# Scan groups taken in pairs in a selective-scan kernel: one multiply, one scan and one product for two groups

## The diff under test

Two groups form a pair. The two DX results of a pair go to two neighbouring PSUM banks, and one multiply by B covers both. One scan of 1010 columns runs over 498 columns, 14 columns of zeros and 498 columns. One product by C covers both. DX now has four banks, which hold two pairs, and DT has one bank in place of two. Decay and state become two buffers of a pair each. The spreads on PE and the exponentials on ACT still go group by group. The semaphore of the scan counts pairs. Two steps of the projection (dt_hi, dx_hi and their low parts) move two groups later, some steps of the first and last slot by one.

```diff
-        decay = [sb(f"decay{k}", [128, PER_TILE, LENGTH]) for k in range(4)]
-        state = [sb(f"state{k}", [128, TOK]) for k in range(4)]
+        decay = [sb(f"decay{k}", [128, 2, BANK]) for k in range(2)]
+        state = [sb(f"state{k}", [128, 2, BANK]) for k in range(2)]
...
-        DT, DX, NSUM, POST, PRE = 0, 2, 5, 6, 7
+        def pair_flat(k):
+            at = (DX + 2 * (k % 2)) * BANK
+            return psum[:, at:at + LONG]
+
+        def pair_rows(k):
+            at = (DX + 2 * (k % 2)) * BANK
+            return psum[:, at:at + 2 * BANK].rearrange("p (g n) -> p g n", g=2)[:, :, 0:TOK]
+
+        def twice(a):
+            return a.unsqueeze(1).to_broadcast([128, 2, TOK])
+
+        DT, DX, NSUM, POST, PRE = 0, 1, 5, 6, 7
...
# POOL
-                for i in range(GROUPS):
-                    pool.wait_ge(scan_done, 16 * h + i + 1)
-                    if not (early(h, 1) and i < 8):
-                        pool.wait_ge(nsum_done, 4 * h + i // 4 - 1)
-                    nc.gpsimd.tensor_tensor(hc[i % 8][:], state[i % 4][:], C[par][:], ALU.mult).then_inc(hc_done, 1)
+                for k in range(PAIRS):
+                    pool.wait_ge(scan_done, PAIRS * h + k + 1)
+                    if not (early(h, 1) and k < 4):
+                        pool.wait_ge(nsum_done, 4 * h + k // 2 - 1)
+                    nc.gpsimd.tensor_tensor(hc_pair[k % 4], state[k % 2][:, :, 0:TOK], twice(C[par][:]), ALU.mult).then_inc(hc_done, 1)
...
# ACT
                 for i in range(GROUPS):
                     act.wait_ge(rep_dt, 16 * h + i + 1)
-                    if not (early(h, 1) and i < 4):
-                        act.wait_ge(scan_done, 16 * h + i - 3)
-                    nc.scalar.activation(decay[i % 4][:, :, 1:LENGTH],
-                                         bank(DT + i % 2).rearrange("p (b t) -> p b t", b=PER_TILE)[:, :, 1:LENGTH],
+                    if i % 2 == 0 and not (early(h, 1) and i < 4):
+                        act.wait_ge(scan_done, PAIRS * h + i // 2 - 1)
+                    nc.scalar.activation(decay[i // 2 % 2][:, i % 2, 0:TOK].rearrange("p (b t) -> p b t", b=PER_TILE)[:, :, 1:LENGTH],
+                                         bank(DT).rearrange("p (b t) -> p b t", b=PER_TILE)[:, :, 1:LENGTH],
                                          ACT.Exp, scale=acol[:, layer, group(i):group(i) + 1]).then_inc(exp_done, 1)
...
# DVE
-                def drive(i):
-                    dve.wait_ge(rep_dx, 16 * h + i + 1)
-                    nc.vector.tensor_tensor(bank(DX + (i + par) % 3), bank(DX + (i + par) % 3), B[par][:], ALU.mult).then_inc(b_done, 1)
+                def drive(k):
+                    dve.wait_ge(rep_dx, GROUPS * h + 2 * k + 2)
+                    nc.vector.tensor_tensor(pair_rows(k), pair_rows(k), twice(B[par][:]), ALU.mult).then_inc(b_done, 1)
...
-                for i in range(GROUPS):
-                    if i + 1 < GROUPS:
-                        drive(i + 1)
+                for k in range(PAIRS):
+                    if k + 1 < PAIRS:
+                        drive(k + 1)
...
-                    dve.wait_ge(exp_done, 16 * h + i + 1)
-                    dve.wait_ge(b_done, 16 * h + i + 1)
-                    if not (early(h, 1) and i < 4):
-                        dve.wait_ge(hc_done, 16 * h + i - 3)
-                    nc.vector.tensor_tensor_scan(state[i % 4][:], decay[i % 4][:].rearrange("p b t -> p (b t)"),
-                                                 bank(DX + (i + par) % 3), 0.0, ALU.mult, ALU.add).then_inc(scan_done, 1)
+                    dve.wait_ge(exp_done, GROUPS * h + 2 * k + 2)
+                    dve.wait_ge(b_done, PAIRS * h + k + 1)
+                    if not (early(h, 1) and k < 2):
+                        dve.wait_ge(hc_done, PAIRS * h + k - 1)
+                    nc.vector.tensor_tensor_scan(state[k % 2][:].rearrange("p g n -> p (g n)")[:, 0:LONG],
+                                                 decay[k % 2][:].rearrange("p g n -> p (g n)")[:, 0:LONG],
+                                                 pair_flat(k), 0.0, ALU.mult, ALU.add).then_inc(scan_done, 1)
...
# PE
-                    if not (early(h, 1) and i < 2):
-                        pe.wait_ge(exp_done, 16 * h + i - 1)
-                    nc.tensor.matmul(bank(DT + i % 2), spreadr[:, g % 8, :], S_dt[par][:, g // 8, :], start=True,
+                    if not (early(h, 1) and i == 0):
+                        pe.wait_ge(exp_done, GROUPS * h + i)
+                    nc.tensor.matmul(bank(DT), spreadr[:, g % 8, :], S_dt[par][:, g // 8, :], start=True,
                                      stop=True).then_inc(rep_dt, 1)
-                    if not (early(h, 1) and i < 3):
-                        pe.wait_ge(scan_done, 16 * h + (i - 2 if i >= 3 else ((-1, 0, -2), (-2, -1, 0))[par][i]))
-                    nc.tensor.matmul(bank(DX + (i + par) % 3), spreadr[:, g % 8, :], S_dx[par][:, g // 8, :], start=True,
+                    if i % 2 == 0 and not (early(h, 1) and i < 4):
+                        pe.wait_ge(scan_done, PAIRS * h + i // 2 - 1)
+                    nc.tensor.matmul(bank(DX + 2 * (i // 2 % 2) + i % 2), spreadr[:, g % 8, :], S_dx[par][:, g // 8, :], start=True,
                                      stop=True).then_inc(rep_dx, 1)
```

More of the change, by code:

```diff
@@ L15 @@
 GCH = CHANNELS // GROUPS
+PAIRS = GROUPS // 2
 BANK = 512
+LONG = BANK + TOK
 CHUNK = 125
@@ L93, in audio_tower @@
         S_dx = [sb(f"S_dx{p}", [128, 2, TOK], f32r) for p in range(2)]
-        decay = [sb(f"decay{k}", [128, PER_TILE, LENGTH]) for k in range(4)]
-        state = [sb(f"state{k}", [128, TOK]) for k in range(4)]
+        decay = [sb(f"decay{k}", [128, 2, BANK]) for k in range(2)]
+        state = [sb(f"state{k}", [128, 2, BANK]) for k in range(2)]
         hc_all = sb("hc_all", [128, 8 * TOK])
         hc = [hc_all[:, k * TOK:(k + 1) * TOK] for k in range(8)]
+        hc_pair = [hc_all[:, 2 * k * TOK:2 * (k + 1) * TOK].rearrange("p (g n) -> p g n", g=2) for k in range(4)]
         cen_w = sb("cen_w", [128, 128])
@@ L258, in project @@
                 return dict(wdt=o, z=o + 1, abs=o + 2, wb=o + 3, exp=o + 3, b=o + 3, ln=o + 4, dt=o + 4, wc=o + 5, c=o + 5,
-                            dx=o + 5, dt_hi=o + 6, dt_lo=o + 6, dx_hi=o + 7, dx_lo=o + 7)
+                            dx=o + 5, dt_hi=o + 8, dt_lo=o + 8, dx_hi=o + 9, dx_lo=o + 9)
             at = dict(sum0=8, sum1=12, sum2=1, sum3=4, relu=5, diag=7, lin=9, lin_b=10, dec=11, resid=12,
@@ L271, in place @@
                 at.update(diag=0, tok=None, h=None, cenm=None, cen=None, sq=None, var=None, lnv=None, rstd=None, normal=0,
-                          **project(2))
+                          **project(3))
             if second or before_last:
@@ L281, in place @@
             if last:
-                at.update(sum3=2, relu=3, diag=5, lin=6, lin_b=7, dec=8, resid=9, r_cenm=10, r_cen=10, r_sq=11, r_var=12, r_ln=13,
-                          r_rstd=14, r_xn=14, r_trh=11, r_htok=12, r_logit=None, r_pexp=None, r_trx=None, r_staged=None,
+                at.update(sum3=2, relu=3, diag=5, lin=7, lin_b=8, dec=9, resid=10, r_cenm=11, r_cen=11, r_sq=12, r_var=13, r_ln=14,
+                          r_rstd=15, r_xn=15, r_trh=12, r_htok=13, r_logit=None, r_pexp=None, r_trx=None, r_staged=None,
                           r_chain={}, scatters=(5, 7, 9, 11))
@@ L289, in audio_tower @@
         PARAM_DMAS = 15
-        CONSTS = 4 + 3 + 3 + LAYERS * 3
+        CONSTS = 5 + 3 + 3 + LAYERS * 3
         @block.sync
@@ L411, in slot @@
                 pool.wait_ge(c_ready, h + 1)
-                for i in range(GROUPS):
-                    pool.wait_ge(scan_done, 16 * h + i + 1)
-                    if not (early(h, 1) and i < 8):
-                        pool.wait_ge(nsum_done, 4 * h + i // 4 - 1)
-                    nc.gpsimd.tensor_tensor(hc[i % 8][:], state[i % 4][:], C[par][:], ALU.mult).then_inc(hc_done, 1)
-                    if route[2] is not None and i in at["scatters"]:
-                        scatter(route[2], scatter_half(h, layer), at["scatters"].index(i))
+                scatters = [i // 2 for i in at["scatters"]]
+                for k in range(PAIRS):
[3 more added lines that the diff above has]
+                    nc.gpsimd.tensor_tensor(hc_pair[k % 4], state[k % 2][:, :, 0:TOK], twice(C[par][:]), ALU.mult).then_inc(hc_done, 1)
+                    if route[2] is not None and k in scatters:
+                        scatter(route[2], scatter_half(h, layer), scatters.index(k))
             run_slots(pool, slot)
@@ L489, in b_rows @@
                 if not early(x, 2):
-                    act.wait_ge(b_done, 16 * (x - 1))
+                    act.wait_ge(b_done, PAIRS * (x - 1))
                 nc.scalar.activation(B[par][:], bank(PRE), ACT.Identity, bias=bbr(layer)).then_inc(b_ready, 1)
@@ L495, in c_rows @@
                 if not early(x, 2):
-                    act.wait_ge(hc_done, 16 * (x - 1))
```

(67 more changed lines are left out.)

## The program it belongs to

```python
y = x
for i in range(NL):                     # NL = 2 layers, D = 128 channels, N = 16 states
    dt = softplus(einsum('bld,de->ble', y, Wdt[i]) + bdt[i])
    Bm = einsum('bld,dn->bln', y, WB[i]) + bB[i]
    Cm = einsum('bld,dn->bln', y, WC[i]) + bC[i]
    a = exp(dt[..., None] * A[i])
    b = (dt * y)[..., None] * Bm[:, :, None, :]
    h = linear_scan(a, b)               # h[t] = a[t] * h[t-1] + b[t], along the tokens
    out = einsum('bldn,bln->bld', h, Cm) + D_skip[i] * y
    y = einsum('bld,de->ble', relu(out), Wlin[i]) + blin[i]
return einsum('bld,do->blo', y, Wdec) + bdec
```

## The kernel as it stood

| | before |
|---|---|
| time, median of 3 | 856.63 us (856.4 to 858.06) |
| span of the profiled execution | 853.7 us |
| PE busy | 609.9 us (71%) |
| DVE busy | 676.6 us (79%) |
| ACT busy | 401.8 us (47%) |
| POOL busy | 530.5 us (62%) |
| multiplies by B on DVE (L890) | 256, 170.2 us, mean 667 ns |
| scans on DVE (L911) | 256, 300.9 us, mean 1178 ns |
| C products on POOL (L416) | 256, 340.2 us, mean 1335 ns |

### One profiled run, no edit

How to read it: one execution, slowest core, us unless ns; L and a number is a source line. 1 busy time by engine, 2 the same in 40 slices (tenths; PEclk the granted TensorE clock), 3 DMA queues, 4 the chain that set the end, 5 groups by cost and what they waited for, 6 DMA issues and landing times. The chain is left out here.

```text
span 853.7 us, 12759 instructions
## 1 busy us (share of the span) xinstructions
PE 609.9 (71%) x2846; PEld 339.3 (40%) x2846; DVE 676.6 (79%) x1284; ACT 401.8 (47%) x810; POOL 530.5 (62%) x522
## 2 busy tenths in 40 slices
PE   4568778777686877878687777858599779997000
PEld 1133233333233333333333233323289779997000
DVE  1299999899989989998998999799847647775212
ACT  1455465655553555555354554534256446664000
POOL 0067767666775677677567767857765667776220
PEclk9878888988976988797788876869869999999555
DMA  8510221020211202021110202020022222211332
GB/s 261 146 33 16 48 49 29 20 48 1 58 37 27 46 16 58 0 57 33 30 41 19 60 2 57 13 51 7 19 63 64 68 68 67 62 58 37 99 103 86
DMA packets 45750, 43.92 MB, mean 51 GB/s; under 512 B 10799, under 2 KB 43172, under 8 KB 45462
## 3 DMA queue, kind: packets, MB, share of 16 engines
q1 hardware_dynamic: 33542, 32.22, 15.1%
q0 software_dynamic: 8128, 9.31, 3.9%
q10 hardware_dynamic: 4048, 2.04, 0.8%
HBM read 15.90 MB, written 11.75 MB: 32 GB/s over the span
## 5 line engine op out<-in xcount | busy, mean ns | idle before, releaser
L416 POOL TENSOR_TENSOR hc_all<-state,C 128x498 f32<-128x498 f32 x256 | 340.2, 1335 | 198.2 <-DVE state L911 191.3
L911 DVE TENSOR_TENSOR_SCAN state<-decay,psum 128x498 f32<-128x498 f32 x256 | 300.9, 1178 | 0.0
L611 ACT ACTIVATE decay<-psum,acol 128x496 f32<-128x496 f32 x256 | 172.8, 677 | 214.2 <-PE psum L1263 213.2
L1267 PE MATMUL psum<-S_dx,spreadr 128*128 128x498 f32 x256 | 133.5, 521 | 119.6 <-DVE state L911 118.1
L890 DVE TENSOR_TENSOR psum<-psum,B 128x498 f32<-128x498 f32 x256 | 170.2, 667 | 30.1 <-PE psum L1267 29.8
L1263 PE MATMUL psum<-S_dt,spreadr 128*128 128x498 f32 x256 | 169.9, 664 | 7.6 <-DMA S_dx<-dx_lo 7.6
L1267 PEld LDWEIGHTS psum<-S_dx,spreadr 128*128 128x128 f32 x256 | 58.2, 227 | 200.9 <-DVE state L911 189.1
L1263 PEld LDWEIGHTS psum<-S_dt,spreadr 128*128 128x128 f32 x256 | 57.6, 225 | 108.2 <-issue 70.9
L436 POOL DMA_INDIRECT results<-hT,goes_now x70 | 70.5, 1008 | 44.3 <-issue 21.5
L405 POOL DMA_INDIRECT queue<-staged,seats x64 | 83.9, 1310 | 19.0 <-issue 11.8
L1345 PE MATMUL psum<-hc_all 128*128 128x128 f32 x560 | 78.6, 285 | 11.7 <-DVE hc_all L1025 11.3
(11 more groups left out here) (155 smaller groups left out, 732.0 us busy)
## 6 DMA issues: line engine op xcount, KB each, us to landing
xg<-queue SPq DMA_DIRECT2D x70, 64.5 KB, 1.8
moe_all<-results SPq DMA_DIRECT2D x16, 250.0 KB
S_dt<-dt_hi SPq DMA_DIRECT2D x32, 124.5 KB, 2.3
S_dx<-dx_hi SPq DMA_DIRECT2D x32, 124.5 KB, 2.4
S_dt<-dt_lo SPq DMA_DIRECT2D x32, 124.5 KB, 2.3
S_dx<-dx_lo SPq DMA_DIRECT2D x32, 124.5 KB, 2.3
moe_all<-w_down SPq DMA_DIRECT2D x1, 2560.0 KB, 13.6
moe_all<-w_up SPq DMA_DIRECT2D x1, 2064.0 KB, 8.9
```

Source lines behind the costliest of these rows:

```text
L416: nc.gpsimd.tensor_tensor(hc[i % 8][:], state[i % 4][:], C[par][:], ALU.mult).then_inc(hc_done, 1)
L611: nc.scalar.activation(decay[i % 4][:, :, 1:LENGTH], bank(DT + i % 2).rearrange("p (b t) -> p b t", b=PER_TILE)[:, :, 1:LENGTH], ACT.Exp, ...
L911: nc.vector.tensor_tensor_scan(state[i % 4][:], decay[i % 4][:].rearrange("p b t -> p (b t)"), bank(DX + (i + par) % 3), 0.0, ALU.mult, AL ...
L1267: nc.tensor.matmul(bank(DX + (i + par) % 3), spreadr[:, g % 8, :], S_dx[par][:, g // 8, :], start=True, stop=True).then_inc(rep_dx, 1)
```

## Forecast, written ahead of the run

DVE was taken to set the scan stage's pace; 3.26 + 1.9 + 0.5 + 1.26 - 0.7 = 6.2 us per pair, 1.5 more after rounding down, at most +190 us, taken as +175, gave 1030 us, range 970 to 1080.

## Measured

New time over old: 1.277, so slower.

| | before | paired |
|---|---|---|
| time, median | 856.51 us (856.08 to 858.06) | 1093.6 us (1090.98 to 1094.88) |
| ratio, 95% interval | | 1.277 (1.275 to 1.280) |
| span of the profiled execution | 853.7 us | 1091.4 us |
| start of the first scan to end of the last, from the timeline of DVE | 562.2 us | 799.1 us |

The account below looks back on a forecast made before the run.

Parts of the forecast that it names:

- a wait in every pair: Scan stage: drive of pair k+1 needs banks and decay buffer just released by the scan of pair k-1; +175 us taken.
- The saving: DVE's drives and scans: two short instructions become one long one, 3.26 us per pair, 0.08 less, 10 us over 128 pairs.
- The chain from a scan's end to the next drive: Exponential 0.68, second dt spread 0.70, second dx spread 0.51; with hand-overs about 1.9 us before the drive can start.
- PE's other work between the two groups: On PE, a state sum or projection of 1.0 us in 11 of 16 pairs, adding about 0.5 us on average.
- DVE's own work: DVE's other work behind a scan, said to fill some 0.7 us of the gap before the next drive.
- DVE's other work and small waits: Scan stage: the 1.26 of 4.6 us per two groups outside drives and scans, put unchanged into the paired sum.
- this frees nothing: POOL's products by C: halving POOL's instructions was said to free nothing that DVE waits for.
- The rounding: Scan stage total: 1.5 us more per pair after rounding down, +190 us over 128 pairs at most, taken as +175.
- The terms of the sum: Time of a pair in the scan stage: 3.26 + 1.9 + 0.5 + 1.26 - 0.7 = 6.2 us, against 4.6 before.
- for waits counted twice: Reason given for rounding the scan stage's added time per pair down to 1.5 us.

## Afterwards

### Why the prediction was right in its main mechanism and too low in its time

The prediction was 1030 us with a range of 970 to 1080; the kernel took 1093.6 us, 13.6 us above the range. The direction and the main mechanism, a wait in every pair, were right; a second cost was missing.

**The main cause: the drive comes ahead of the scan, and its banks are freed only by the scan before it.** A drive is DVE's multiply by B, which prepares a pair for its scan. DVE drives pair k+1 before it scans pair k, but with two pairs of DX banks PE's dx spreads of pair k+1 may start only when the scan of pair k-1 has ended. DVE, which was busy for 96% of the stage, then stands still in most pairs (95 of the 128 drives have over 0.1 us of idle time before them): its idle time before the drives went from 30.1 to 216.6 us, and in the stage as a whole from 23 to 211 us, 188 of the 237 us. With the drive moved to just before its own scan, and nothing else changed, the paired kernel took 903.5 us in place of 1093.6, still 47 us more than the kernel before. And the unpaired kernel with two DX banks in place of three, so with the same reuse distance, took 973.2 us in place of 856.8. So the distance alone costs 116 us, without any pair.

**The saving was forecast as 10 us, and that is about what came.** From start to start a pair's drive and scan take 1.11 and 2.17 us (medians where the next instruction follows at once), 3.28 us against 2 x 0.58 + 2 x 1.10 = 3.36 for two groups; summed over the stage they went from 430 to 423 us. The busy sums of the page (441 against 471 us) promise 30 us, but there neighbouring records overlap by about 0.08 us, and half as many instructions overlap half as often.

**The chain from a scan's end to the next drive was forecast as 1.9 us where nothing else stands in it; it is 1.73 us on average in the 14 such pairs.** The links were right: exponential, dt spread, dx spread. Not all of them carry weight, though: with four decay buffers, which free the exponential from the scan, the kernel took 1090.8 us, 3 us less than with two. PE takes its spreads in order, and the first dx spread still waits for the scan (222.8 us of waits there).

**PE's other work between the two groups was forecast as 0.5 us per pair, and it costs about that.** Over the 96 drives that follow a scan of the same slot, the mean time from the scan's end to the drive is 3.00 us, against 2.23 us in the 27 of them without such work. There is more of it than the 0.5 us suggests: 29 of the 96 had about 1.05 us, and 37 had 1.87 us on average. A state sum of eight matmuls took 1.04 us at a granted clock of 1.00 in the kernel before, and 1.89 us at 0.50 in the paired one. But with this work put behind the spreads of both groups the kernel took 1033.65 us, 60 us less, or 0.47 us per pair.

**DVE's own work was said to fill 0.7 us of the gap; it fills 1.2 us.** It does so in part because it is itself held up, as told next. That the sum of the waiting still came out near, 1.9 + 0.5 - 0.7 = 1.7 us forecast for a pair and 211 / 128 = 1.65 us of idle time measured, is in part luck. Of the 1.65 us, 0.18 were there before.

**The step that failed: DVE's other work and small waits, 1.26 us per pair in the kernel before, were taken over unchanged. Of POOL's products by C, now half as many and twice as long, it was only said that this frees nothing; what the longer product might hold was not asked.** It holds DVE. DVE's other work in the stage went from 109 to 165 us, 0.44 us per pair, which the sum did not have. These are lines of the paired kernel's timeline (start us, duration, instruction):

```profile
405.56 2.31 POOL L431 TENSOR_TENSOR hc_all<-state,C 128x996 f32<-128x996 f32 x1 [4.79 <-DVE state L934]
...
407.01 1.20 DVE L910 TENSOR_TENSOR psum<-psum,B 128x996 f32<-128x996 f32 x1 [1.52 <-PE psum L1291]
...
410.79 0.65 DVE L789 SCALAR_TENSOR_TENSOR dt<-zpre,zexp 128x498 f32<-128x498 f32 x1
410.95 2.64 POOL L431 TENSOR_TENSOR hc_all<-state,C 128x996 f32<-128x996 f32 x1 [3.08 <-DVE state L934]
411.47 2.65 DVE L794 TENSOR_TENSOR dx<-dt,Y 128x498 f32<-128x498 f32 x1
```

POOL's product starts right behind the end of a scan, just where DVE does its other work. The multiply for dx, both of whose inputs lie in SBUF, starts at 411.47 and ends at 414.12, 0.53 us after the product's end at 413.59: it waited for the product and then ran. The operation for dt got in 0.16 us before the product and took 0.65 us. The drive, which reads PSUM, ran its 1.20 us beside the product. Groups of the multiply for dx and of the operation for dx_lo, here from the kernel before, then from the page of the paired kernel:

```profile
L774 DVE TENSOR_TENSOR dx<-dt,Y 128x498 f32<-128x498 f32 x16 | 10.4, 651 | 0.0
L788 DVE TENSOR_TENSOR dx_lo<-dx,dx_hi 128x498 fp32r<-128x498 f32 x16 | 10.4, 650 | 0.0
```
```profile
L808 DVE TENSOR_TENSOR dx_lo<-dx,dx_hi 128x498 fp32r<-128x498 f32 x16 | 40.3, 2520 | 0.0
...
L794 DVE TENSOR_TENSOR dx<-dt,Y 128x498 f32<-128x498 f32 x16 | 38.7, 2417 | 0.5
```

The hold was there in the kernel before as well. Its operation for Y, 0.68 us on average in the paired kernel, took 3.5 to 3.7 us in four of eight tiles, this one among them:

```profile
230.59 1.23 POOL L405 DMA_INDIRECT queue<-staged,seats  x1 [0.19 <-issue]
231.09 3.73 DVE L762 TENSOR_TENSOR Y<-cen,rstd 128x498 f32<-128x498 f32 x1
231.85 2.43 POOL L416 TENSOR_TENSOR hc_all<-state,C 128x498 f32<-128x498 f32 x2
```

It started while another POOL operation ran, and ended at 234.82 us, 0.54 us after the second of two products. Which of the three it waited for first the trace does not show.

The Trainium skill, page "SBUF — State Buffer", section "SBUF: two separate sides", states that VectorE with two SBUF inputs and a GpSimd operation that reads SBUF take a shared port pair as an exclusive lock, and that the later one blocks until the first has finished. The trace agrees: the multiply for dx took 2.65 us where 0.65 us is its own time, and the drive, with one input in PSUM, took its usual 1.20 us.

With POOL's product cut to one column the paired kernel took 1053.8 us, only 40 us less, since the rest of the shortened work turned into waiting for PE. With the drive late as well, where hardly any waiting for PE hides it, the same cut brought 98 us, from 903.5 to 805.5 us. So in the change as made the wait for the banks is the main cause, worth 190 us alone, and POOL's product the second, worth 40 us alone.

**The rounding was luck.** The terms of the sum come to 6.22 us for a pair, 1.62 us more than the 4.60 before, which is 207 us over 128 pairs. The forecast made 190 of this and then took 175, "for waits counted twice". The waiting was in fact less than the sum had it: 1.7 us per pair is 218 us, and DVE's idle time grew by 188. So the 32 us taken off fit, though no reading showed how much to take. Of the 62 us between the 175 forecast and the 237 measured, 56 are the other work that the sum lacked; with it the forecast would have been about 1088 us.

**What stays open:** how much of the 188 us of waiting is owed to the lower clock alone. The granted clock of the stage fell together with the growing waits, from 0.82 to 0.70, and was 0.83 again when they were gone. That fits a clock that follows the waits and lengthens PE's part of them, but no run held it fixed. How much the single DT bank adds is open too, as no run gave the paired kernel two.

### What to carry to other kernels

When an in-order engine prepares item k+1 ahead of item k, count which earlier item has to be finished for that preparation: if it is the one that the engine has just finished, every other engine's step between the two adds to the bottleneck's time. Making items larger in the same memory shortens this distance. Two things helped here: the preparation moved to just before its own item, a change of one line, took 190 us off 1094; and in the unpaired kernel a third bank in place of two was worth 116 us. In this kernel a longer product on GpSimd (POOL) also held VectorE's (DVE's) operations with two SBUF inputs for longer, so look at what runs right behind the moment at which it starts, not at whether GpSimd itself is in time.

### What the runs showed of the hardware that was not expected

- A multiply of 650 ns on DVE, with both inputs in SBUF, took 2417 to 2520 ns on average when POOL's product of 2420 ns started just before it. The hold also strikes small operations: in the paired kernel the 16 compares of 125 x 32 elements into `hot` took 1428 ns on average, and 196 ns with the product cut to one column of each group.
- Joining two DVE instructions of 498 columns into one saved 0.05 us for a multiply (1.11 against 2 x 0.58) and 0.03 us for a scan (2.17 against 2 x 1.10), from start to start.
- The granted clock in the scan stage was 0.82 before, 0.70 in the paired kernel, in which PE's dx spreads waited 215.6 us for DVE, and 0.83 with the drive late, where they waited 111.8 us. A sum of eight matmuls took 1.04 us where the granted clock was 1.00 (2.4 GHz) and 1.89 us where it was 0.50 (1.2 GHz).
